# Attention in a graph network: TensorE handles two steps at a time, and the order of its work within them changes

### Which function is being tuned?

```python
def _L2_gnn_ref(flow_x, graph, Wh, bh, W_out, b_out):
    NEG_INF = -1e+16
    def gat_layer(x, graph, W, b):
        h = x @ W
        s = jnp.einsum('bnd,bmd->bnm', h, h) * graph
        s = jnp.where(s == 0.0, NEG_INF, s)
        a = jax.nn.softmax(s, axis=2)
        return jnp.einsum('bnm,bmd->bnd', a, h) + b
    heads = jax.vmap(lambda W, b: gat_layer(flow_x, graph, W, b))(Wh, bh)
    cat = ...                      # heads side by side, per node
    x = jax.nn.leaky_relu(cat, negative_slope=0.01)
    out = gat_layer(x, graph, W_out, b_out)
    return jax.nn.leaky_relu(out, negative_slope=0.01)

x = _layernorm(x + _L0_gnn_ref(...))
x = _layernorm(x + _L1_gnn_ref(...))
x = _layernorm(x + _L2_gnn_ref(x, adj, ...))
x = _layernorm(x + _L3_gnn_ref(...))
```

### What does the change do?

TensorE's loop goes over pairs of steps. In a pair it issues the transposes of the first step, the values of two steps, any of the head's further products due there, the transposes of the second step, the scores of two steps, and then the head product and the keys where they fall in that pair. The scores of steps `first + 4` and `first + 5` are thus both issued behind the transposes of step `first + 1`. ScalarE reads the head product and the slots behind the exponential of the same turn of its loop, and VectorE inverts the sums and scales the context a turn earlier. The last values, the last head product and the output layer's last reads are placed anew.

```diff
@@ -360,15 +360,12 @@
 
 def head_slots(heads):
 
-    slots = []
-    for i in range(max(heads, 1)):
-        done = 8 * i + 8
-        if heads:
-            if i >= 1:
-                slots.append((done - 17, "keys", i))
-            slots += [(done + (1 if i < heads - 1 else 0), "sums", i), (done + 6, "mix", i)]
-        else:
-            slots += [(done, "fold", 0), (done + 4, "fold", 1)]
+
+    if not heads:
+        return [(8, "fold", 0), (8, "fold", 1)]
+    slots = [(-1, "keys", 1)]
+    for i in range(heads):
+        slots += [(8 * i - 5, "keys", i)] * (i >= 2) + [(8 * i + 8, "sums", i), (8 * i + 12 if i < heads - 1 else 8 * i + 9, "mix", i)]
     return sorted(slots)
 
 
@@ -384,8 +381,7 @@
     H2 = N // 2
     LAST = 2 * NI - 1
     slots = head_slots(heads)
-    head_steps = {} if out else {8 * i + (12 if i < NI - 1 else 11): i for i in range(NI)}
-    last_step = max([slots[-1][0], *head_steps]) + 1
+    head_after = {} if out else {8 * i + 11: i for i in range(NI - 1)}
     keys = lambda i: a.xt_halves if out else a.keys[i % 2]
     values = lambda block: (a.h2 if out else k.xn[:, :, 0, :])[:, 2 * (block % G) + block // G, :]
     half_of = lambda t, h: t[:, h * H2:(h + 1) * H2]
@@ -401,8 +397,8 @@
         sem(n) for n in ("rinv_ready", "ctx_ready", "head_done", "leaky_ready", "mixed", "out_step", "first_keys", "first_keys_read", "h2_turned", "h2_read"))
     slot_of = {(kind, i): m for m, (_, kind, i) in enumerate(slots)}
 
-    def at_step(step):
-        return [m for m in range(len(slots)) if slots[m][0] == step]
+    def at(place):
+        return [m for m in range(len(slots)) if slots[m][0] == place]
 
     with nc.Block() as block:
         if prefetch is not None:
@@ -429,8 +425,8 @@
             def turn_probs(q):
 
                 pe.wait_ge(probs_ready, q + 1)
-                if q - 1 in head_steps:
-                    pe.wait_ge(leaky_ready, head_steps[q - 1] + 1)
+                if q - 1 in head_after:
+                    pe.wait_ge(leaky_ready, head_after[q - 1] + 1)
                 for h in range(2):
                     if q >= 1:
                         pe.wait_ge(turned_read, 2 * (q - 1) + h + 1)
@@ -466,7 +462,7 @@
             def head(i, step):
 
                 pe.wait_ge(ctx_ready, i + 1)
-                pe.wait_ge(turned_read, 2 * min(step + 1, ST))
+                pe.wait_ge(turned_read, 2 * step + 2)
                 for t in range(2):
                     last = nc.tensor.matmul(half_of(k.pair, t), a.wh[tile_of(t), i, :], a.ctx[tile_of(t), :], start=True, stop=True)
                 last.then_inc(head_done, 1)
@@ -496,35 +492,42 @@
                         last = nc.tensor.transpose(k.wide[i][:, (j % 2) * P:(j % 2 + 1) * P], a.ctx[:, j * P:(j + 1) * P], k.ident[:, :])
                 last.then_inc(slot_done, 1)
 
-            full, column_tiled = ("keys", "fold"), ("sums", "mix")
             if not out:
                 nc.tensor.matmul(k.bank_m, a.gram[:, 0, :], a.xt_halves[:, :], start=True, stop=True).then_inc(first_keys, 1)
             for q in range(4):
                 scores(q)
                 if q == 1:
-                    for m in at_step(-1):
+                    for m in at(-1):
                         slot(m)
-            for step in range(last_step):
-                n, c = divmod(step - G, G)
-                live = 0 <= n < LAST
-                if step < ST:
-                    turn_probs(step)
-                for m in at_step(step):
-                    if slots[m][1] in full:
-                        slot(m)
-                if live and c == 3:
-                    weigh_values(n, c)
-                if step + 4 < ST:
-                    scores(step + 4)
-                if step in head_steps:
-                    head(head_steps[step], step)
-                if live and c < 3:
-                    weigh_values(n, c)
-                for m in at_step(step):
-                    if slots[m][1] in column_tiled:
-                        slot(m)
-                if step in (ST - 1, ST):
-                    weigh_last_values(step - ST + 1)
+            for first in range(0, ST, 2):
+                n, piece = divmod(first - G, G)
+                turn_probs(first)
+                if 0 <= n < LAST:
+                    weigh_values(n, piece)
+                    weigh_values(n, piece + 1)
+                if first == ST - 2:
+                    weigh_last_values(0)
+                for m in at(first):
+                    slot(m)
+                turn_probs(first + 1)
+                for q in (first + 4, first + 5):
+                    if q < ST:
+                        scores(q)
+                if first + 1 in head_after:
+                    head(head_after[first + 1], first + 1)
+                for m in at(first + 1):
+                    slot(m)
+            if out:
+                weigh_last_values(1)
+                for m in at(ST):
+                    slot(m)
+            else:
+                for m in at(ST):
+                    slot(m)
+                weigh_last_values(1)
+                head(NI - 1, ST - 1)
+                for m in at(ST + 1):
+                    slot(m)
             if out:
                 return
 
@@ -583,19 +586,22 @@
             if not out:
                 act.wait_ge(first_keys, 1)
                 nc.scalar.activation(a.keys[0][:, :], k.bank_m, ACT.Copy).then_inc(first_keys_read, 1)
-            for m in at_step(-1):
+            for m in at(-1):
                 read_slot(m)
             for q in range(2):
                 exponentials(q)
-            for step in range(last_step + 1):
-                if step - 1 in head_steps:
-                    read_head(head_steps[step - 1])
-                for m in at_step(step - 1) if step else ():
-                    read_slot(m)
-                if step < ST:
-                    read_turned(step)
+            for step in range(ST):
+                read_turned(step)
                 if step + 2 < ST:
                     exponentials(step + 2)
+                if step in head_after:
+                    read_head(head_after[step])
+                for m in at(step):
+                    read_slot(m)
+            for m in at(ST):
+                read_slot(m)
+            if not out:
+                read_head(NI - 1)
             if out:
                 return
             act.wait_ge(h2_turned, 1)
@@ -666,24 +672,25 @@
             scaled_scores(0)
             for q in range(2):
                 shifted_scores(q)
-            for step in range(last_step + 1):
+            for step in range(ST):
                 if step + 2 < ST:
                     shifted_scores(step + 2)
                 i, c = divmod(step, NC)
                 if out:
-                    if step == 7:
+                    if step == ST - 1:
                         read_out(0)
-                    if step == 8:
                         invert_sums(0)
-                        read_out(1)
-                        finish(0)
-                    if step == 9:
-                        finish(1)
                 else:
-                    if c == 0 and i >= 1:
-                        invert_sums(i - 1)
-                    if c == 3 and i >= 1:
+                    if c == NC - 1:
+                        invert_sums(i)
+                    if c == 2 and i >= 1:
                         context(i - 1)
+            if out:
+                read_out(1)
+                for n in range(2):
+                    finish(n)
+            else:
+                context(NI - 1)
             if out:
                 return
 
```

### What does the profiler show before the change?

How to read it: one execution, slowest core, us unless ns; L and a number is a source line. 1 busy time by engine, 2 the same in 40 slices (tenths; PEclk the granted TensorE clock), 3 DMA queues, 4 the chain that set the end, 5 groups by cost and what they waited for, 6 DMA issues and landing times. The chain is left out here.

```text
span 526.6 us, 6616 instructions; the slowest of 8 cores (523.2 to 526.6 us)
## 1 busy us (share of the span) xinstructions
PE 439.0 (83%) x2478; PEld 213.9 (41%) x2478; DVE 379.8 (72%) x510; ACT 282.3 (54%) x431; POOL 92.7 (18%) x53
## 2 busy tenths in 40 slices
PE   4589587478999999999999999967839789999981
PEld 1224233134545545454545555624623432343321
DVE  0007966289987979888888989149464799999954
ACT  1000011347776767767676777517632396989921
POOL 1000000000000000000000000000012367889940
PEclk9879979599999999999999999998977899999985
DMA  7979100140000000000000000000005000000000
GB/s 218 252 135 303 63 7 0 37 123 1 1 1 1 1 1 0 2 2 0 1 1 0 1 2 0 1 1 0 1 12 150 0 1 0 1 1 1 0 1 20
DMA packets 13615, 17.70 MB, mean 34 GB/s; under 512 B 8960, under 2 KB 10240, under 8 KB 13456
## 3 DMA queue, kind: packets, MB, share of 16 engines
q1 hardware_dynamic: 13584, 17.28, 12.1%
HBM read 17.02 MB, written 0.26 MB: 33 GB/s over the span
## 5 line engine op out<-in xcount | busy, mean ns | idle before, releaser
L613 DVE TENSOR_TENSOR l_scaled_scores<-wide,adj_rows 128x1024 f32<-128x1024 f32 x72 | 88.0, 1222 | 20.5 <-PE wide L426 19.9
L546 ACT ACTIVATE l_probs<-l_probs,l_neg_max 128x1024 f32<-128x1024 f32 x72 | 82.8, 1150 | 33.4 <-DVE l_neg_max L625 33.4
L557 ACT ACTIVATE l_probs_t<-pair 128x512 f32<-128x512 f32 x144 | 77.8, 592 | 31.6 <-PE pair L438 31.4
L438 PE MATMUL pair<-ident,l_probs 128*128 128x128 f32 x576 | 78.9, 280 | 15.8 <-ACT l_probs_t L557 7.2
L625 DVE CUSTOM_DVE_ANT_0 l_probs<-l_scaled_scores,l_probs 128x1024 f32<-128x1024 f32 x72 | 87.7, 1218 | 0.1
L438 PEld LDWEIGHTS pair<-ident,l_probs 128*128 128x128 f32 x576 | 62.1, 141 | 55.6 <-ACT l_probs L546 30.4
L426 PE MATMUL wide<-l_keys,l_xt 64*128 64x512 f32 x256 | 73.2, 652 | 0.7 <-ACT l_keys L585 0.7
L451 PE MATMUL spare<-l_probs_t,xn 128*64 128x256 f32 x480 | 65.0, 392 | 0.0
L620 DVE TENSOR_SCALAR l_probs<-l_scaled_scores 128x1024 f32<-128x1024 f32 x72 | 53.1, 738 | 7.7 <-PE pair L438 7.6
L451 PEld LDWEIGHTS spare<-l_probs_t,xn 128*64 128x64 f32 x480 | 29.1, 136 | 47.6 <-issue 33.7
L1114 DVE SCALAR_TENSOR_TENSOR adj_rows<-l_hT,l_agg_e,wide 128x1024 f32<-128x1024 f32 x32 | 40.8, 1278 | 2.4 <-PE wide L902 1.7
(11 more groups left out here) (261 smaller groups left out, 534.1 us busy)
## 6 DMA issues: line engine op xcount, KB each, us to landing
adjT<-in_adjT SPq DMA_DIRECT2D x8, 512.0 KB, 10.0
adj_rows<-in_adj SPq DMA_DIRECT2D x8, 512.0 KB, 9.7
adjT_early<-in_adjT SPq DMA_DIRECT2D x1, 2048.0 KB, 9.8
l_adjT_late<-in_adjT SPq DMA_DIRECT2D x1, 2048.0 KB, 9.8
l_w_raw<-in_weight SPq DMA_DIRECT2D x2, 768.0 KB, 18.4
l_whT<-in_WhT SPq DMA_DIRECT2D x2, 256.0 KB, 20.0
l_wh<-in_Wh SPq DMA_DIRECT2D x2, 256.0 KB, 4.7
l_maskT<-in_HT SPq DMA_DIRECT2D x2, 256.0 KB, 3.9
```

The lines of the kernel that those rows point to most:

```text
L438: last = nc.tensor.transpose(k.pair[:, mc * P:(mc + 1) * P], a.probs[q % 3][:, mc * P:(mc + 1) * P], k.ident[:, :])
L546: nc.scalar.activation(a.probs[q % 3][:, :], a.probs[q % 3][:, :], ACT.Exp, bias=a.neg_max[:, col:col + 1], scale=-1.0, accum_out=a.sums[: ...
L557: nc.scalar.activation(a.probs_t[n % 2][:, h * G:(h + 1) * G, turned_columns(c)], turned_block[:, h * G:(h + 1) * G, :], ACT.Copy).then_in ...
L613: nc.vector.tensor_tensor(by_parity(a.scaled_scores[q % 2][:, :]), by_parity(k.wide[q % 2][:, :]), adj_by_parity(q % NC), ALU.mult).then_i ...
```

### How fast was the old version?

| | |
|---|---|
| time, median of 3 runs | 529.85 us (529.81 to 530.16) |
| profiled execution: its own time / span of its slowest core | 528.38 us / 526.6 us |
| busy in the span: PE, DVE, ACT | 439.0, 379.8, 282.3 us |
| busy from 210 to 260 us (heads): PE, DVE, ACT | 48.26, 42.70, 35.12 of 50 us |
| busy from 360 to 372 us (output pass): PE, DVE, ACT | 9.21, 12.00, 9.32 of 12 us |
| granted TensorE clock in both stretches | 1.00 and 0.98 |
| first matmul of the row sums in two heads that follow each other | 231.74 and 260.98 us |
| transposes of a step, x72 in all | 78.9 us busy |

### What was expected?

TensorE sets the pace before the change; after it, late scores were to delay transposes. Seven heads 6.3 us, the first head about 0.8 and the output pass about 1 sum to +8.1 us: 538.0 us, range 530.0 to 545.0.

### Faster or slower?

The edit cost 3.3% of the run time.

The time went from 530.00 us to 547.24 us (median of 4 runs, 546.48 to 548.96): a ratio of 1.033, 95% interval 1.0304 to 1.0355. The direction was forecast, the size was not: +17.2 us against +8.1.

A forecast was written before the change was run, and what follows sets the result against it.

The forecast's parts named there:

- That TensorE sets the pace: Heads before the change: TensorE busy 48.26 of 50 us, VectorE 42.70; expected not to stay the bound after it.
- fewer changes of array tiling: TensorE, pairs of steps: two changes fewer at 0.12 us each, some 7.7 us saved over 64 steps if TensorE stayed bound.
- The chain of the heads: Heads: late scores delay the next transposes through scaling, exponential and copies; a head takes 30.1 us, 0.9 more.
- The 5.9 us from the late scores to the next transposes: Pair with the head product: 1.17 + 2.40 + 1.15 + 1.19 us, making the pair 9.9 us against 9.1.
- the sum outside the steady heads: First head, all plain, adds about 0.8 us and the output pass about 1, beside 6.3 for seven heads.
- The end of the heads: Last head: counted among the seven heads that each take 0.9 us more.
- The output pass: Pass behind the heads, where VectorE is full now: adds about 1 us.
- The other side that was named: Heads: two steps of ready probabilities hide later scores, 0.24 us per pair kept, about 523 us; chance of faster 0.13.

### Why was the prediction wrong?

**The main cause of the loss.** The change issues the scores of a pair's first step behind the transposes of its second, one step of TensorE's work later than before. VectorE and ScalarE take their work in order. On VectorE the row minimum of the step before stands behind the scaling of these late scores; on ScalarE that step's exponential waits for the minimum, and the read of the head product stands behind the exponential. In the changed kernel TensorE stood idle 1.36 us ahead of the transposes that follow (0.87 before; 2.42 us in the last head that has such transposes), and a head took 30.26 us instead of 29.24. With only the head read put ahead of that exponential the kernel took 536.14 instead of 547.24 us, 11.1 of the 17.2 us lost; with the output pass also in its old order 531.34 us, 1.0026 of the kernel before. With the scores put forward and VectorE's context back in its old place it took 522.32 us. So the two moves together, late scores and early context, cost about 25 us by what stands in line behind them (547.24 less 522.32), and what is left of the change is worth 7.7 us (529.99 less 522.32).

**That TensorE sets the pace, and that fewer changes of array tiling are worth 7.7 us if it stayed so: nearly right as a price, not as an outcome.** The prediction put 0.12 us on a change of tiling, from scores ahead of another tiling and values ahead of the same, two kinds of matmul. Two scores in a row took 1.92 us instead of 2 x 1.05. The Trainium skill, TensorEngine Tiling (Array Packing), Key Properties, says that changing the tiling mode drains TensorE; the trace agrees as far as scores ahead of another tiling took 1.05 us, and two together less than twice that. The 522.32 us came with five such changes a pair instead of six. Three of the four pairs of a head hold no idle time of TensorE in it, and each took about 0.15 us less than before (a plain pair 6.04 instead of 6.20). The fourth, with the head product, gave the other half of the 1.00 us by which a head fell; there the idle time ahead of the next transposes is 0.20 us instead of 0.87.

**The chain of the heads: right in its sum.** It was put at 6.4 us for a plain pair, 6.9 with row sums, 9.9 with the head product, 6.9 with the mix, 30.1 for a head; the trace has 6.44, 6.96, 10.19, 6.67 and 30.26. The 5.9 us from the late scores to the next transposes came out at 5.92; the 0.3 us that the pair with the head product took beyond its 9.9 are idle time ahead of its second transposes, and the pair with the mix made up for most of it. That the scores come too late and that the head read stands behind the exponential is what the runs showed; that they meet through VectorE's order, the prediction did not say.

**What failed: the sum outside the steady heads.** All durations were taken from stretches at a granted clock of 1.00, and the last head was priced like any other. By its terms the first seven heads were to lose 6.2 us, the last 0.9 and the output pass about 1. On the slowest core they lost 7.4, 5.0 and 5.8 us (over the cores 7.4 to 9.2, 1.2 to 5.0 and 5.1 to 6.4). So two terms were mis-sized.

- The end of the heads, put at 0.9 us. No keys fill the gap behind the last head product that has transposes behind it, TensorE stood idle 2.42 us there, and the granted clock fell from 1.00 to 0.66 on the slowest core; it fell on seven of the eight. Values of two steps that take 1.95 us at full clock took 3.68 us. On the core whose clock stayed at 1.00 this end lost 1.2 us, so the lower clock makes up to 3.8 of the 5.0. With useless matmuls in the gaps, and no other change, the clock stayed at 1.00 behind the last head on all cores, and the kernel took 543.24 instead of 547.24 us. The Trainium skill, TensorE: Matmul & The Clock Gate, section "HAM oscillation — how this bites in real kernels", tells of waits between bursts of matmuls after which the next burst starts at the halved clock; this trace agrees for the 2.42 us here, but two idle times as long in the first head of the same core left the clock at 1.00.
- The output pass, put at about 1 us. Its transposes of the second and the fourth step wait for copies behind the late exponentials, with no values yet to fill the time: TensorE idled 2.35 us ahead of the transposes of the second step, and the clock fell to 0.50 there. With only the pass's order put back it took 39.85 us on two of the four cores of one die and 41.2 and 42.1 us on the other two, behind heads as slow as the changed ones. With the scores put forward and the context back it took 40.1 us on all cores, so its new end, with the last values and both output products moved, costs about 0.25 us net.

**The other side that was named** (probabilities already made hide the late scores, 523 us) did not occur in the changed kernel. 522.32 us came with the scores no longer late, so that the two numbers meet is chance.

**What the first theory after the result missed.** Putting only the scores forward gave 543.44 us. VectorE's context, moved a turn earlier by the change, then stood 1.60 us waiting for the values of two steps, and the exponential was as late as ever. Both moves delay the same exponential, and undoing one shows only the other. The context alone in its old place, with late scores, was not tried; in the changed kernel the context ran without a wait of its own and ended as the late scores came, so nothing there shows that it costs.

**Open.** With the output pass alone in its old order the time was 544.28 us, 3.0 us less, though in the trace heads and pass together took some 5 us less on the cores of one die. The runs spread over 5 us, and their slower cores show the lower clock; which idle time lowered it was not traced. Also not tried was VectorE's order: the row minimum put ahead of the next step's scaling would cut the link between late scores and exponential.

### What carries over to other kernels?

Before an engine's work is grouped to save its own overhead, follow each result that is issued later through the in-order queues behind it: what stands behind the late item on ScalarE or VectorE, though it needs nothing from it, is late too, and here two such delays cost three times what the rest of the change saved. When such a delay is undone and the time hardly moves, look for a second wait that delays the same instruction before the theory is dropped. When idle time of TensorE is forecast to grow, ask what runs right behind it, and price that at the lower clock as well.

### What did the runs show of the hardware that was not expected?

The clock did not follow the length of TensorE's idle time alone. Behind 1.36 us in every steady head of the changed kernel it stayed at 1.00. Idle times of 2.4 us, in the first head and in the last, were followed by a lower clock on some cores and not on others, from the same program. Behind the one in the last head the granted clock was 0.66 from 335 to 340 us on core 6, the slowest, and 1.00 on core 2. Behind one in the first head it was the other way round (core 6, then core 2; the clock is the third number from the end):

```profile
115.00:120.00 5.00, 3.47 (x21) 2.09 (x22) 4.41 (x7) 4.09 (x8) 0.00 (x0) 1.00 0.02 5
...
115.00:120.00 5.00, 4.53 (x16) 2.02 (x16) 3.93 (x6) 3.17 (x6) 0.00 (x0) 0.66 0.01 2
```

From the row sums of the seventh head to those of the last it took 25.15 us on core 2 and up to 28.05 on core 6. With the scores alone put forward the idle time was 1.94 to 1.95 us in every steady head, and on core 2 some heads took 29.85 and some 31.4 to 31.5 us. So cores that had agreed within 0.1 us came apart by 3 us, and the slowest of eight is the one that counts.
